# Skewed position scores: who adds the step, who fills the keys, and in which order the writes go

## What was changed

Mask times step and the sum become one VectorE operation for each of the four blocks of 128 rows, four for each head and side, and GpSimd's operation and its tile go. `stage` has four heads a side where it had two (`NW` is 4). The key fill moves from VectorE, one for both pairs of a group, to ScalarE, one for each pair. The stage's writes go ahead of those of parts and ends in a slot, and these are spread over three slots, each part behind a semaphore of its own.

```diff
-        mask_t = sb("mask_t", [P, 4, NB, P])
-        stage = sb("stage", [P, 2, 2 * NB, P])
+        stage = sb("stage", [P, NW, 2 * NB, P])
...
+        qk_piece, e_piece = sem("qk_piece"), sem("e_piece")
-        raw_ps, t_made, m_done = sem("raw_ps"), sem("t_made"), sem("m_done")
-        w_out = [[sem(f"w_out{side}{a}") for a in range(2)] for side in range(2)]
+        raw_ps, m_done = sem("raw_ps"), sem("m_done")
+        w_out = [[sem(f"w_out{side}{a}") for a in range(NW)] for side in range(2)]
...
             def load_query_side(u):
-                sp.wait_ge(w_out[0][u % 2], slot_count(u, 2))
+                sp.wait_ge(w_out[0][u % NW], slot_count(u, NW))
...
             def load_key_side(u):
-                sp.wait_ge(w_out[1][u % 2], slot_count(u, 2))
+                sp.wait_ge(w_out[1][u % NW], slot_count(u, NW))
...
-                sp.dma_start(dst, stage[:, u % 2, NB * side:NB * (side + 1), :]).then_inc(w_out[side][u % 2], 16)
-            def parts_to_dram(n):
-                for g in range(QG * n - RING, QG * n):
-                    sp.wait_ge(stacked[g % RING], stack_count(g))
-                sp.wait_ge(qk_parts, n + 1)
-                for i in range(3):
-                    write_q_parts(sp, i)
-                    write_k_parts(sp, i)
-            def ends_to_dram(n):
-                sp.wait_ge(e_parts, n + 1)
-                for i in range(3):
-                    write_q_ends(sp, i)
-                    write_k_ends(sp, i)
+                sp.dma_start(dst, stage[:, u % NW, NB * side:NB * (side + 1), :]).then_inc(w_out[side][u % NW], 16)
+            def parts_to_dram(n, i):
+                if i == 0:
+                    for g in range(QG * n - RING, QG * n):
+                        sp.wait_ge(stacked[g % RING], stack_count(g))
+                if i < 2:
+                    sp.wait_ge(qk_piece, 2 * (n - 1) + i + 1)
+                else:
+                    sp.wait_ge(qk_parts, n + 1)
+                write_q_parts(sp, i)
+                write_k_parts(sp, i)
+            def ends_to_dram(n, i):
+                if i < 2:
+                    sp.wait_ge(e_piece, 2 * (n - 1) + i + 1)
+                else:
+                    sp.wait_ge(e_parts, n + 1)
+                write_q_ends(sp, i)
+                write_k_ends(sp, i)
             def stack(g):
...
-                if hp == 8 and 0 < n < B:
-                    ends_to_dram(n)
                 for kr, side in raws_at(u):
                     for a in range(2):
                         write_skewed(2 * kr + a, side)
+                if hp == 6 and 0 < n < B:
+                    parts_to_dram(n, 0)
+                    parts_to_dram(n, 1)
                 if hp == 7 and 0 < n < B:
-                    parts_to_dram(n)
+                    parts_to_dram(n, 2)
+                    ends_to_dram(n, 0)
+                if hp == 8 and 0 < n < B:
+                    ends_to_dram(n, 1)
+                    ends_to_dram(n, 2)
-                if u == 4:
+                if u == 2:
                     later_loads()
-                if (u + 9) % QG == 0 and 2 <= (u + 9) // QG < NG:
-                    stack((u + 9) // QG)
+                for g in range(2, NG):
+                    if u == QG * g - (8 if g % QG == 0 else 9):
+                        stack(g)
             def load_shared(b):
...
             def base_pair(k, i):
-                pe.wait_ge(k_whole, heads[0] // QG + 1)
+                pe.wait_ge(k_whole, k + 1)
...
+            def fill_keys(g, a):
+                k = 2 * (g % RING) + a
+                act.wait_ge(stacked[g % RING], stack_count(g))
+                act.activation(k_rows[:, k, T:2 * KW], k_rows[:, k, 0:2 * KW - T], ACT.Identity,
+                               scale=fixed_sb[:, 6:7], bias=fixed_sb[:, 7:8]).then_inc(k_whole, 1)
             def copy_pv(g):
...
+                    if half == 1 and u % QG < 2 and 0 <= u // QG + 1 < NG:
+                        fill_keys(u // QG + 1, u % QG)
...
-            def step_mask(u, side):
-                n, h = u // H, u % H
-                pool.wait_ge(aux_read, read_count("D", n))
-                if u >= 2:
-                    pool.wait_ge(m_done, raw_count(u - 2, side) + 1)
-                pool.tensor_tensor(mask_t[:, raw_count(u, side) % 4, :, :], mask_sb[:, :].unsqueeze(1).to_broadcast([P, NB, P]),
-                                   D_sb[:, n % 2, side, :, h].unsqueeze(2).to_broadcast([P, NB, P]), ALU.mult).then_inc(t_made, 1)
-            def split_part(i, parts, src, left, ones, done):
+            def split_part(n, i, parts, src, left, ones, piece, done):
                 value = src if i == 0 else left
-                    link(pool.tensor_tensor(parts[i], value, ones, ALU.mult))
+                    pool.tensor_tensor(parts[i], value, ones, ALU.mult).then_inc(piece, 1)
+                    pool.wait_ge(piece, 2 * (n - 1) + i + 1)
                     link(pool.tensor_tensor(left, value, parts[i], ALU.subtract))
             def split_qk(n, i):
-                split_part(i, [q[:, :, :] for q in part], qk[:, :, :], rest[:, :, :], one_b, qk_parts)
+                split_part(n, i, [q[:, :, :] for q in part], qk[:, :, :], rest[:, :, :], one_b, qk_piece, qk_parts)
             def split_ends(n):
-                    split_part(i, [q[:, :] for q in e_part], e_f[:, :], e_f[:, :], one_sb[:, :].to_broadcast([P, T]), e_parts)
+                    split_part(n, i, [q[:, :] for q in e_part], e_f[:, :], e_f[:, :], one_sb[:, :].to_broadcast([P, T]), e_piece, e_parts)
             def residual(p):
...
             def slot(u):
-                for kr, side in raws_at(u + 1):
-                    for a in range(2):
-                        step_mask(2 * kr + a, side)
                 if hp == 0 and 1 < n < B:
...
             def step_cols(n):
-                    dve.wait_ge(t_made, raw_count(H * (n - 1) - 1, 1) + 1)
+                    dve.wait_ge(m_done, raw_count(H * (n - 1) - 1, 1) + 1)
             def values(n):
...
             def make_skewed(u, side):
-                r = raw_count(u, side)
+                r, n, h = raw_count(u, side), u // H, u % H
-                dve.wait_ge(t_made, r + 1)
-                if u >= 2:
-                    dve.wait_ge(w_out[side][u % 2], slot_count(u - 2, 2))
-                dve.tensor_tensor(stage[:, u % 2, NB * side:NB * (side + 1), :], ps[:, ring_bank("r", r), :].rearrange("p (n s) -> p n s", n=NB),
-                                  mask_t[:, r % 4, :, :], ALU.add).then_inc(m_done, 1)
-            def fill_keys(g):
-                g0 = 2 * (g % RING)
-                dve.wait_ge(stacked[g % RING], stack_count(g))
-                dve.tensor_scalar(k_rows[:, g0:g0 + 2, T:2 * KW], k_rows[:, g0:g0 + 2, 0:2 * KW - T],
-                                  fixed_sb[:, 6:7], fixed_sb[:, 7:8], ALU.mult, ALU.add).then_inc(k_whole, 1)
+                dve.wait_ge(aux_read, read_count("D", n))
+                if u >= NW:
+                    dve.wait_ge(w_out[side][u % NW], slot_count(u - NW, NW))
+                for t in range(NB):
+                    last = dve.scalar_tensor_tensor(stage[:, u % NW, NB * side + t, :], mask_sb[:, :], D_sb[:, n % 2, side, t, h:h + 1],
+                                                    ps[:, ring_bank("r", r), t * P:(t + 1) * P], ALU.mult, ALU.add)
+                last.then_inc(m_done, 1)
             def score_min(u, i):
...
-                        if u % QG == 0 and 0 <= u // QG + 1 < NG:
-                            fill_keys(u // QG + 1)
                         for kr, side in raws_at(u):
                             make_skewed(2 * kr, side)
```

More of the change, by code:

```diff
@@ L285, in adaln_layer @@
         h2_in = [qk[:, i, :] for i in range(2)]
-        base_lo = stage[:, :, :, :].rearrange("p s n c -> p (s n c)").rearrange("p (b n c) -> p b n c", b=4, n=NB)
-        base_hi = mask_t[:, :, :, :]
+        base_rows = stage[:, :, :, :].rearrange("p s n c -> p (s n c)").rearrange("p (b n c) -> p b n c", b=B, n=NB)
         def base(b):
-            return (base_lo if b < 4 else base_hi)[:, b % 4, :, :]
+            return base_rows[:, b, :, :]
         ps = ctx.enter_context(nc.psum_tensor("ps", [P, 8, T], F32))
```

## The computation

```python
Q, K, V = heads(x @ Wq.T + bq), heads(x @ Wk.T + bk), heads(x @ Wv.T + bv)
rel = arange(t)[None, :] - arange(t)[:, None]
rel_pos = clip(rel + 64, 0, 127)
p2c_pos = clip(-rel + 64, 0, 127)
scores = einsum('bhqd,bhkd->bhqk', Q, K) * scale
c2p = einsum('bhqd,shd->bhqs', Q, pos_key) * scale
c2p = take_along_axis(c2p, rel_pos[None, None], axis=-1)
p2c = einsum('bhkd,shd->bhks', K, pos_query) * scale
p2c = swapaxes(take_along_axis(p2c, p2c_pos[None, None], axis=-1), -1, -2)
probs = softmax(scores + c2p + p2c, axis=-1)
ctx = einsum('bhqk,bhkd->bhqd', probs, V)
```

## Where the time went without the edit

| what | value |
|---|---|
| time, median of 3 | 1210.11 us (1209.32 to 1216.07) |
| profiled execution, its own time | 1209.57 us |
| its span in the trace | 1207.5 us |
| busy PE / DVE / ACT / POOL, share of the span | 86% / 63% / 61% / 50% |
| mask times step on POOL (L1144) | x256, 264.1 us busy, mean 1054 ns |
| sum into the stage on DVE (L1327) | x256, 165.9 us busy; 87.4 us idle before it |
| of that idle time ended by DMA skewed<-stage | 63.7 us, 19 times |
| 200 to 400 us: PE busy, granted clock, DMA share | 175.39 us, 0.93, 0.88 |

### Profiler output for the unedited kernel

How to read it: one execution, slowest core, us unless ns; L and a number is a source line. 1 busy time by engine, 2 the same in 40 slices (tenths; PEclk the granted TensorE clock), 3 DMA queues, 4 the chain that set the end, 5 groups by cost and what they waited for, 6 DMA issues and landing times.

```text
span 1207.5 us, 25660 instructions
## 1 busy us (share of the span) xinstructions
PE 1033.2 (86%) x8503; PEld 748.8 (62%) x8503; DVE 761.5 (63%) x2142; ACT 736.1 (61%) x1321; POOL 601.8 (50%) x564
## 2 busy tenths in 40 slices
PE   5268799798978898887979788979999888999995
PEld 3146466565656566565656565756666456999995
DVE  6476577577758775875786587758676364333332
ACT  3058587676777686767857676777788421333332
POOL 3365258538655763674476538554541320444441
PEclk9999899898989898988989899989999999999998
DMA  7998999798888889887988799889994433666656
GB/s 196 269 291 266 281 299 313 242 338 269 256 260 294 259 275 303 274 266 250 343 269 260 245 328 285 256 270 287 314 320 137 148 97 96 201 202 203 207 189 222
DMA packets 318661, 304.33 MB, mean 252 GB/s; under 512 B 20499, under 2 KB 290388, under 8 KB 318388
## 3 DMA queue, kind: packets, MB, share of 16 engines
q1 hardware_dynamic: 302754, 286.75, 75.4%
q0 software_dynamic: 4544, 9.38, 2.2%
q10 hardware_dynamic: 11234, 6.56, 2.0%
HBM read 200.43 MB, written 104.20 MB: 252 GB/s over the span
## 4 chain that ended last, share of the span: by engine, by line
PE 57%; DVE 14%; DMA 13%; SPq 7%; issue 6%; ACT 2%; POOL 0%; DVEq 0%; POOLq 0%; ACTq 0%
PE ps L583 36%; PE ps L709 11%; PE ps L586 6%; DMA skewed<-stage 5%; DVE score L1344 4%; DMA winc<-skewed 3%; DVE stage L1327 3%; SPq L362 2%; DMA qk_rows<-e_part 2%; SPq L367 2%; PE ps L729 1%; DMA pT<-expert_rows 1%; PE ps L890 1%; DMA qk<-h_cols 1%; ACT score L1008 1%
## 5 line engine op out<-in xcount | busy, mean ns | idle before, releaser
L1144 POOL TENSOR_TENSOR mask_t<-mask_sb,D_sb 128x512 f32<-128x512 f32 x256 | 264.1, 1054 | 371.9 <-DVE stage L1327 351.7
L1008 ACT ACTIVATE score<-score,low 128x512 f32<-128x512 f32 x512 | 342.6, 723 | 113.6 <-DVE low L1344 112.2
L1344 DVE CUSTOM_DVE_ANT_0 score<-ps,winc 128x512 f32<-128x512 f32 x512 | 330.9, 684 | 111.9 <-PE ps L586 98.6
L1002 ACT ACTIVATE pT<-ps 128x512 f32<-128x512 f32 x512 | 279.2, 596 | 149.1 <-PE ps L709 147.2
L709 PE MATMUL ps<-id_sb,score 128*128 128x128 f32 x2048 | 282.0, 283 | 13.3 <-ACT pT L1002 13.3
L709 PEld LDWEIGHTS ps<-id_sb,score 128*128 128x128 f32 x2048 | 245.4, 149 | 16.8 <-issue 14.5
L1327 DVE TENSOR_TENSOR stage<-ps,mask_t 128x512 f32<-128x512 f32 x256 | 165.9, 683 | 87.4 <-DMA skewed<-stage 63.7
L583 PE MATMUL ps<-k_rows,q_rows 64*128 64x192 bf16 (+3 forms) x1024 | 106.3, 286 | 92.4 <-DVE stage L1327 46.0
L586 PE MATMUL ps<-id_sb,winp 128*128 128x128 f32 x792 | 170.9, 302 | 0.0
L583 PE MATMUL ps<-pT 128*128 128x128 f32 (+1 forms) x940 | 160.9, 328 | 8.0 <-DMA pT<-in_wpq 7.2
L583 PEld LDWEIGHTS ps<-pT 128*128 128x128 f32 x940 | 145.0, 191 | 20.2 <-DMA pT<-in_wpq 7.2
(11 more groups left out here) (194 smaller groups left out, 1065.4 us busy)
## 6 DMA issues: line engine op xcount, KB each, us to landing
skewed<-stage SPq DMA_DIRECT2D x256, 256.0 KB, 5.4
winp<-skewed SPq DMA_DIRECT2D x128, 512.0 KB, 6.0
winc<-skewed SPq DMA_DIRECT2D x128, 512.0 KB, 7.7
pT<-in_w_cat SPq DMA_DIRECT2D x39, 576.0 KB, 3.9
q_rows<-qk_rows SPq DMA_DIRECT2D x32, 256.0 KB, 3.6
k_rows<-qk_rows SPq DMA_DIRECT2D x32, 256.0 KB, 4.0
qk_rows<-part SPq DMA_DIRECT2D x15, 384.0 KB
pT<-expert_rows SPq DMA_DIRECT2D x39, 130.0 KB, 2.2
```

The lines of the kernel that those rows point to most:

```text
L1002: act.activation(pT[:, u % NPT, :, i * P:(i + 1) * P], ps[:, PT_BANK + o % 2, :].rearrange("p (n q) -> p n q", n=NB), ACT.Copy).then_inc(p ...
L1008: act.activation(score[:, o % NS, :], score[:, o % NS, :], ACT.Exp, scale=-1.0, bias=low[:, o % NS:o % NS + 1]).then_inc(exps, 1)
L1144: pool.tensor_tensor(mask_t[:, raw_count(u, side) % 4, :, :], mask_sb[:, :].unsqueeze(1).to_broadcast([P, NB, P]), D_sb[:, n % 2, side, :, ...
L1344: dve.tensor_tensor_reduce(score[:, o % NS, :], ps[:, ring_bank("s", o), :], winc[:, w0:w0 + T], -1.0, 3.0e38, ALU.add, ALU.min, low[:, o ...
```

## Expected

Attention was taken as bound by TensorE with stalls reaching it through VectorE. Gains of 45 us (stage wait) and 5 (key fill), less 15 for longer VectorE turns, gave 35 us off: 1175 us, between 1140 and 1212.

## On the chip

The kernel now needs 0.68% more time.

| what | before | changed |
|---|---|---|
| time, median of 10 runs each | 1213.38 us | 1221.34 us (1217.32 to 1225.1) |
| ratio | | 1.0068 (95% interval 1.0047 to 1.0088) |
| profiled execution, its own time / its span | 1209.57 / 1207.5 us | 1221.89 / 1220.1 us |
| busy VectorE | 761.5 us | 829.3 us |
| busy GpSimd | 601.8 us | 337.4 us |

What follows compares the result with a forecast made beforehand.

Steps and rivals of the forecast that it cites:

- 15 had been forecast: VectorE's longer turns on the sums, in stretches where TensorE waits for a bank, would give back 15 us.
- 50 had been forecast: Gains reaching TensorE: some 45 us of the 63.7 us stage wait, and 5 us from moving the key fill.
- a small operation priced at 0.21 us: VectorE's sums: four 128x128 operations at 0.21 us, 0.84 us a side and head against 0.60, adding 61 us.
- A term put at nothing: Read-back of stacked rows at each new sequence: the prediction names no wait or cost for it.
- the stage's stall: VectorE's wait before the sums for stage transfers to DRAM, 63.7 us in 19 times; some 45 us would reach TensorE.
- The key fill: Leaving VectorE at 1460 ns each, 47 us in all, it would give TensorE 5 us; VectorE ends about 15 us busier.
- Nothing ended on GpSimd: The masks' 264 us leave GpSimd, which mostly waited; no gain in time was counted for this.
- The way to slower that was named: VectorE's four operations not overlapping, 0.29 us each: 143 us more less 47 of fill, near 1235 us; chance of slower 0.14.
- DMA as a limit: DMA, busy at 0.88 between 200 and 400 us, would limit what a shorter stage can win; no separate chance given.

## Review

### Why the prediction was wrong

The main cause: the sums that VectorE forms with the step became longer by 0.43 us for each head and side, 256 x 0.43 = 110 us of its time, in stages where TensorE waits for the banks that these sums free. With a single operation of 128x512 in their place, the step left out and all else as changed, the kernel took 1182.55 us where the changed one took 1221.34 us, and TensorE's waits for the sums were 4.4 us where they were 40.4 us. So the sums' length cost 38.8 us, where 15 had been forecast. The rest of the change gave 28.7 us against the kernel before (1211.24 us beside it), where 50 had been forecast. The two misses are of like size, 24 and 21 us. The first alone decides between a gain and none: with four plain sums, near the pace that was forecast, the kernel took 1192.61 us, 20 us under the kernel before (1212.76 us beside it).

TensorE's waits between 60 and 900 us show where both terms went:

| what TensorE waited for | before | changed | changed, single sum |
|---|---|---|---|
| VectorE's sums into the stage | 42.8 us | 40.4 us | 4.4 us |
| VectorE's score operations | 49.4 us | 23.1 us | 21.8 us |
| stacked rows read back | none | 35.8 us | 35.4 us |

- **The step that failed: a small operation priced at 0.21 us.** The prediction took this from a plain product of 128x128 in the trace, and so had 0.84 us for four. The operation used multiplies by a column of the step and adds; it takes 0.258 us, 1.03 us for four, against 0.60 us for the one of 128x512. Four plain sums in the same place took 0.196 us each and the kernel 1192.61 us, some 10 us above the single sum; that is near what the prediction had priced and charged (0.21 us, 15 us of time). The other 29 us or so come from the form. The fixed cost of many small operations is what the Trainium skill warns of for operands in SBUF, in "VectorE: DVE Perf Modes", section "The TRN2 errata": the latency is paid between instructions, and tiles of 512 elements or more spread it. The trace agrees in kind: 128x128 at 0.196 us is a third of the 0.60 us of 128x512, for a quarter of the work.

- **A term put at nothing: the read-back of a new sequence's rows.** The forecast let 45 us of the stage's stall reach TensorE. The stall did go: VectorE's 63.7 us of waits for the stage's transfers fell to none, and with them seven long waits of TensorE, 37.8 us. But the last writes of a sequence's rows (the ends), which had stood ahead of the stage's writes of their slot, now stood behind them, and the read-back of each new sequence's first group came one slot later, so TensorE now stood for those rows, 35.8 us in seven times. One stall of about 5 us a sequence was exchanged for another. Moving the read-back alone one slot earlier moved the wait to the queue and the windows behind it and left the time at 1218.84 us; moving the last writes and the read-back brought 1206.59 us, 14.8 us less, with 25.5 us of waits for windows in place of the 35.8. The same with the single sum was not run.

- **The key fill: too much of VectorE's time, too little of TensorE's.** The prediction took 32 x 1.46 = 47 us of fill off VectorE's load and so had it some 15 us busier; by the whole run the fill was busy 37.9 us at 1184 ns, and VectorE ended 67.8 us busier (829.3 against 761.5 us). For TensorE it expected 5 us from the fill. In the kernel before, five fills took about 4 us each while GpSimd ran masks and a split beside them, and TensorE waited 21.6 us behind those five. These waits are gone in the changed kernel, and some 20 us is thus an estimate, from the trace, of what the fill's part was worth. It made good some of what the read-back took. "Nothing ended on GpSimd" was so in the list of waits and still not the whole: GpSimd's work reached TensorE through the length of VectorE's.

- **What VectorE's longer turn costs.** From one sum to four plain ones, 47 us more of VectorE's time (256 x 0.185) cost about 10 us of time; from these to the changed form, 63 us more (256 x 0.245) cost about 29 us. The second part seems the dearer, but each cost is known to about 6 us, and no run shows why it would be.

- **The way to slower that was named** was of the right kind: four operations that don't overlap, 0.29 us each, and 1235 us. They do overlap, yet 0.258 us stands between 0.21 and 0.29, and so does the time.

- **DMA as a limit** did not show: in the kernel with the single sum the DMA share rose to 0.91 over 60 to 900 us, from 0.88, with the time 38.8 us shorter.

When the four operations alone were put into the kernel before and GpSimd's masks taken out, it took 1229.43 us, 18.2 us more. This fits the two terms above: 38.8 us for the longer sums, less some 20 us for the five waits behind the long fills, which that edit takes away too (no fill there is longer than 1.5 us).

Left open: no run moved the key fill alone, so its 20 us are read from traces and not tested, and so is what the fill costs on ScalarE, where it is busy 45.0 us (704 ns each, where 0.5 us had been estimated) and ends 2.6 us of TensorE's waits. The four heads of stage and the new order of the writes were not separated either.

### What to carry to other kernels

Price an instruction by the same operation at the same shape, from start to start of its neighbours; another operation of the same shape was off by a quarter here, over 1024 instructions. Read a group's longest instruction beside its mean: the fills' 1184 ns were many of 0.5 to 0.9 us and five of 4 us, and only the five reached TensorE. An engine for which nothing waits can still lengthen another engine's work, as GpSimd's did here; taking that work away helps there, and costs where it lands, above all on the engine that frees the banks of the busiest one. When a queue's writes are spread out to clear one stall, follow the last of them to the one who reads it back: that chain is the next wait.

### What the runs showed of the hardware

A per-column multiply-and-add of 128x128 from PSUM holds VectorE for 0.258 us in a row of its kind, a plain sum of the same operands 0.196 us; single durations are 342 and 279 ns, so each starts about 0.08 us before the one ahead has ended.

The key fill on VectorE, 128x768 in bfloat16 from and to SBUF, took 0.47 us at its shortest and 3.96 to 4.08 us in five cases, each beside three GpSimd operations in a row, two masks and a split. The one of 399.20 us ended at 403.18 us, 0.23 us after the third of them (402.95 us): it was held through all three. In the mean it took 1184 ns, and 508 ns once the masks were gone. The Trainium skill states in "GPSIMD Engine Reference", section "Specifications", that GpSimd's SBUF interfaces are shared with VectorE, with contention where VectorE's instruction runs in a mode of two ports or has two SBUF inputs. The 3.98 us beside GpSimd's 2.06 and 1.89 us agrees with the contention; which mode the fill ran in no run here shows. The sums from PSUM did not suffer: 684 ns with a single sum and no masks on GpSimd, 683 ns before.
